# Attention b's first four query products moved from the head of the attention into the stage ahead of it

**Profile.** One profiled execution on the slowest core, in us unless ns is written; L12 is line 12 of the kernel. 1 busy time (PEld: TensorE's weight loads), 2 busy tenths in 40 slices (PEclk: granted clock), 3 DMA queues, 4 the chain that ended last, 5 costly groups with the idle time before them and its releaser, 6 DMA issues. The chain is left out here.

```text
span 770.2 us, 13259 instructions
## 1 busy us (share of the span) xinstructions
PE 675.7 (88%) x4948; PEld 471.3 (61%) x4948; DVE 482.8 (63%) x934; ACT 420.3 (55%) x866; POOL 137.0 (18%) x116
## 2 busy tenths in 40 slices
PE   3999889988688789869999999999999999487786
PEld 2655434434477648347777777767676877186675
DVE  4666788893866863365655565546564655865666
ACT  1556657785279532145556565646465645420794
POOL 4001211121223000004040312222222200521200
PEclk9999999999889999579999999999999999688798
DMA  3000200000480020000000101000000000000001
GB/s 123 1 2 3 83 30 2 3 3 1 111 308 1 21 65 1 17 21 19 10 20 2 28 2 28 2 14 15 16 14 15 14 2 1 1 0 1 1 1 55
DMA packets 11934, 20.33 MB, mean 26 GB/s; under 512 B 2688, under 2 KB 9088, under 8 KB 11744
## 3 DMA queue, kind: packets, MB, share of 16 engines
q1 hardware_dynamic: 11456, 18.64, 8.2%
q10 hardware_dynamic: 416, 0.85, 0.3%
HBM read 13.85 MB, written 1.05 MB: 19 GB/s over the span
## 5 line engine op out<-in xcount | busy, mean ns | idle before, releaser
L229 DVE TENSOR_REDUCE nmax<-banks 128x1 f32<-128x256 f32 (+7 forms) x128 | 96.5, 754 | 80.3 <-PE banks L182 79.7
L180 PE MATMUL banks<-k_hl,q_hl 128*128 128x512 f32 (+3 forms) x576 | 138.2, 367 | 6.6 <-DVE q_hl L1705 3.7
L255 ACT ACTIVATE prob_b<-banks,nmax 128x256 f32<-128x256 f32 (+7 forms) x128 | 94.9, 742 | 66.5 <-DVE nmax L229 65.0
L180 PEld LDWEIGHTS banks<-k_hl,q_hl 128*128 128x128 f32 x576 | 94.3, 191 | 34.3 <-issue 16.5
L761 DVE TENSOR_REDUCE nmp<-banks 128x2 f32<-128x1024 f32 (+3 forms) x96 | 87.8, 953 | 20.3 <-PE banks L650 14.1
L247 ACT ACTIVATE pT_b<-banks 128x512 f32<-128x512 f32 (+2 forms) x96 | 52.0, 542 | 70.7 <-PE banks L191 70.3
L191 PE MATMUL banks<-ident,prob_b 128*128 128x128 f32 x576 | 85.9, 276 | 0.3 <-ACT pT_b L247 0.3
L1713 POOL TENSOR_TENSOR swp<-swp,sin 64x1024 f32<-64x1024 f32 x14 | 33.3, 2376 | 272.8 <-DMA swp<-xn 272.8
L204 PE MATMUL banks<-pT_b,c_tok 128*64 128x128 f32 x1152 | 77.0, 278 | 0.6 <-DVE oT_b L237 0.5
L857 ACT ACTIVATE pT_a<-banks 128x512 f32<-128x512 f32 (+3 forms) x136 | 58.5, 482 | 29.5 <-PE banks L674 28.8
L204 PEld LDWEIGHTS banks<-pT_b,c_tok 128*64 128x64 f32 x1152 | 61.6, 136 | 11.1 <-issue 10.1
(11 more groups left out here) (249 smaller groups left out, 1162.7 us busy)
## 6 DMA issues: line engine op xcount, KB each, us to landing
swp<-xn SPq DMA_DIRECT2D x28, 128.0 KB, 2.3
wT<-in_w_heads_turned SPq DMA_DIRECT2D x1, 3072.0 KB, 12.8
w_ob<-in_L_attn_b_W_o SPq DMA_DIRECT2D x1, 2048.0 KB, 18.0
xn<-in_w_fc_turned SPq DMA_DIRECT2D x1, 1024.0 KB, 4.9
tok<-in_w_proj_turned SPq DMA_DIRECT2D x1, 1024.0 KB, 8.9
w_idx<-in_L_attn_b_W_idx SPq DMA_DIRECT2D x1, 1024.0 KB, 5.0
out<-x SPq DMA_DIRECT2D x8, 128.0 KB, 1.8
w_qkv<-in_L_attn_a_Wqkv ACTq DMA_DIRECT2D x1, 768.0 KB, 5.4
```

Of the source, the lines that this page charges most:

```text
L180: ins = pe.matmul(out, q, kk[:, c0:c0 + n], start=(m == 0), stop=(m == len(ps) - 1 and not last))
L229: dve.tensor_reduce(k.nmax[:, qt_of[i], units[u][0] * hu + j:units[u][0] * hu + j + 1], scores_of(i), AX.X, ALU.max, negate=True).then_inc ...
L255: act.activation(probs_of(i, 0, nk), scores_of(i), ACT.Exp, bias=k.nmax[:, qt_of[i], h:h + 1], accum_out=k.den[:, qt_of[i], h:h + 1]).then ...
```

**Starting point.**

| | before |
|---|---|
| median of 3 runs | 768.89 us (766.79 to 769.2) |
| the profiled execution | 771.93 us, its span 770.2 us |
| mean granted clock of TensorE | 0.937 |
| PE / PEld / DVE / ACT / POOL busy | 88% / 61% / 63% / 55% / 18% |

**Task.**

```python
c, cp = x @ W_c, x @ W_cp                       # 64 and 192 columns
q_c = (cp @ W_qc)                               # 16 heads of 128
k_c = (c @ W_kc)
q_r = _apply_rope(cp @ W_qr, cos, sin)          # 16 heads of 64
k_r = _apply_rope(x @ W_kr, cos, sin)           # shared by all heads
q, k = concatenate([q_c, q_r]), concatenate([k_c, k_r])
scores = einsum(q, k) / sqrt(D_K + D_R)         # causal mask
attn = softmax(scores) @ (c @ W_v)
# a small sparse attention: 8 index heads, the top 8 tokens of each by a gate
io = mean(softmax(sel @ W_sq @ (sel @ W_sk).T / sqrt(ID)) @ (sel @ W_sv) @ W_iout)
out = (attn + io) @ W_o
```

**Change tried.** The four first query products, their raw copies, swaps, cosine and rotary parts leave the head of attention b and stand in prepare_b, between the sparse steps 6 and 9. The head products of the heads 4 to 7 (a 1) keep their place behind sparse step 5; those of heads 8 to 15 (a 2, a 3) go behind the query products. The four products take the banks 0 to 5 in turn with the other jobs. Attention b opens with the splits alone. Buffers move to make room: the queries' rotary buffers are allocated before ffn 1, which uses them for w_qr and o_raw meanwhile, and the finish of attention b keeps its high weights in the place of aw1 and two eighths of its low parts in that of cp1 and cp1_lo. The method bodies product, raw, cosine, rope_first, hi_first and lo_first stay as they are.

```diff
     order = ([("vo", n) for n in range(8)] + [("a", 0)] + [("x", t) for t in range(NT)]
              + [("sparse", 1), ("k", 0), ("k", 1), ("cp", 0), ("sparse", 2), ("cp", 1), ("sparse", 3), ("cp", 2)]
-             + [("sparse", 4), ("cp", 3), ("sparse", 5), ("a", 1), ("sparse", 6), ("a", 2), ("sparse", 7), ("a", 3)]
-             + [("sparse", 8), ("c", 0), ("sparse", 9), ("sparse", 10)])
-    jobs = [x for x in order if x[0] != "sparse"]
+             + [("sparse", 4), ("cp", 3), ("sparse", 5), ("a", 1), ("sparse", 6), ("q", 0), ("q", 1), ("sparse", 7), ("q", 2)]
+             + [("sparse", 8), ("q", 3), ("sparse", 9), ("a", 2), ("c", 0), ("sparse", 10), ("a", 3)])
+    ring = [x for x in order if x[0] != "sparse"]
+    queries.banks = {i: n % 6 for n, (what, i) in enumerate(ring) if what == "q"}
+    jobs = [x for x in ring if x[0] != "q"]
+    bank_of = {x: n % 6 for n, x in enumerate(ring)}
...
+            queries.sync_first(sp)
...
+            def free(n):
+
+                if n >= 6 and ring[n - 6][0] == "q":
+                    pe.wait_ge(queries.s("q_raw"), ring[n - 6][1] + 1)
+                    pe.wait_ge(queries.s("q_cos"), ring[n - 6][1] + 1)
+                elif n >= 6:
+                    done(ring[n - 6])
+                    if ring[n - 6] in lo_jobs:
+                        pe.wait_ge(s("lo"), lo_jobs.index(ring[n - 6]) + 1)
+
+            def query(n, m):
+                free(n)
+                done(("a", 0))
+                done(("cp", 3))
+                pe.wait_ge(s("lo"), max(lo_jobs.index(x) for x in (("a", 0), ("cp", 2), ("cp", 3))) + 1)
+                queries.product(pe, m)
+
             def job(n, what, i):
                 b = k.ps[:, n % 6, :]
-                if n >= 6:
-                    done(jobs[n - 6])
-                    if jobs[n - 6] in lo_jobs:
-                        pe.wait_ge(s("lo"), lo_jobs.index(jobs[n - 6]) + 1)
...
-            for n, (what, i) in enumerate(jobs):
-                b = k.ps[:, n % 6, :]
+            for what, i in ring:
+                if (what, i) == ("q", 0):
+                    act.wait_ge(s("v_smax"), 1)
+                    act.activation(k.sprob[:, :], k.sprob[:, :], ACT.Exp, bias=k.scol[0:J, 0:1], accum_out=k.scol[0:J, 1:2])\
+                        .then_inc(s("exp"), 1)
+                if what == "q":
+                    queries.raw(act, i)
+                    continue
+                b = k.ps[:, bank_of[(what, i)], :]
...
             dve.tensor_reduce(k.scol[0:J, 0:1], k.sprob[:, :], AX.X, ALU.max, negate=True).then_inc(s("v_smax"), 1)
+            lo(("a", 1))
             dve.wait_ge(s("exp"), 1)
             c.step(dve.reciprocal(k.scol[0:J, 2:3], k.scol[0:J, 1:2]))
             dve.tensor_scalar(k.sprob[:, :], k.sprob[:, :], k.scol[0:J, 2:3], None, ALU.mult).then_inc(s("v_prob"), 1)
-            lo(("a", 1))
+            queries.cosine(dve, 0)
             sparse_done(7)
             dve.tensor_copy(k.chain[0:J, 0:IH], ps7[0:J, 0:IH]).then_inc(s("v_pm"), 1)
-            lo(("a", 2))
+            queries.cosine(dve, 1)
             sparse_done(8)
             dve.tensor_copy(k.chain[:, 8:8 + IH], ps6[:, 0:IH]).then_inc(s("v_m"), 1)
+            queries.cosine(dve, 2)
             sparse_done(9)
             dve.tensor_copy(k.chain[:, 16:16 + IH], ps7[:, 0:IH]).then_inc(s("v_io"), 1)
+            queries.rope_first(dve, 0)
+            queries.cosine(dve, 3)
             dve.wait_ge(s("khi"), 1)
             c.step(dve.tensor_tensor(k.k_lo[:, :], k.key[:, :], k.k_hi[:, :].bitcast(F32), ALU.subtract))
+            queries.rope_first(dve, 1)
+            lo(("a", 2))
+            queries.rope_first(dve, 2)
             sparse_done(10)
             dve.wait_ge(s("row_zero"), 1)
             for j in range(4):
                 last = c.start(dve.tensor_copy(k.row[32 * j:32 * j + 1, :], ps6[32 * j:32 * j + 1, 0:D]))
             c.wait(last)
+            queries.rope_first(dve, 3)
             lo(("a", 3))
...
-        return self.k.ps[:, m if m < 4 else 7, :]
+        return self.k.ps[:, self.banks[m] if m < 4 else 7, :]
...
-    def pe_first(self, pe):
-        for m in range(4):
-            self.product(pe, m)
-
     def dve_first(self, dve):
-        for m in range(4):
-            self.cosine(dve, m)
-            if m >= 2:
-                self.rope_first(dve, m - 2)
         for m in range(2):
             self.lo_first(dve, m)
 
     def act_first(self, act):
-        for m in range(4):
-            self.raw(act, m)
         for m in range(2):
             self.hi_first(act, m)
...
-        if i in (0, 1):
-            self.rope_first(dve, i + 2)
         if i in (2, 3):
             self.lo_first(dve, i)
...
-    def sync(self, sp):
-
+    def sync_first(self, sp):
         k, s = self.k, self.s
         for m, (h, half) in enumerate(self.FIRST):
...
+            k.qs = sb("qs", [P, 4, S], F32, b)
+            k.q1, k.swp = k.qs[:, 0:2, :], k.qs[:, 2:4, :]
+            k.qraw = k.xn[:, :, :].rearrange("p a b -> p (a b)").rearrange("p (a b) -> p a b", a=2)
+            queries = QueriesB(ctx, nc, k)
...
-                    k.w_qr = sb("w_qr", [P, 2, NH * DR], F32, f)
+                    k.w_qr = k.qs[:, 2:4, :]
+                    k.o_raw = k.qs[:, 0:2, :].rearrange("p a b -> p (a b)").rearrange("p (t d) -> p t d", d=D)
...
-            k.o_hi, k.o_lo = sb("o_hi_b", [P, 8, S], F32R, b), sb("o_lo_b", [P, 8, S], F32R, b)
+            k.o_hi, k.o_low = sb("o_hi_b", [P, 8, S], F32R, b), sb("o_lo_b", [P, 6, S], F32R, b)
+            k.o_lo = lambda g, sl: k.o_low[:, g, sl] if g < 6 else (k.cp1, k.cp1_lo)[g - 6][:, sl]
             k.row_all = sb("row_all", [P, D], F32, b)
-            k.wo_hi = sb("wo_hi_b", [P, 8, D], F32R, b)
+            k.wo_hi = k.aw1[:, :, :].rearrange("p a b -> p (a b)").rearrange("p (g d) -> p g d", d=D)
```

More of the change, by code:

```diff
@@ L102, in layer_stats, with attention @@
     chain.wait(last)
-def attention(nc, ctx, k, name, hu, passes, value, width, lag_short, pool_unit=None, extra=None):
-    s = Stage(ctx, nc, name)
+def attention(nc, k, s, hu, passes, value, width, lag_short, pool_unit=None, extra=None):
     units = [(g, qt) for g in range(NH // hu) for qt in range(NT)]
@@ L147, in attention @@
     if extra is not None:
-        extra.bind(s, steps, units)
+        extra.bind(steps, units)
     def even(n):
@@ L159, in _ @@
         def _(pe):
-            if extra is not None:
-                extra.pe_first(pe)
             for i in range(rounds):
@@ L1010, in lo @@
         eng.wait_ge(s("o_hi"), n + 1)
-        eng.tensor_tensor(k.o_lo[:, g, sl], k.oT[:, g, sl], k.o_hi[:, g, sl].bitcast(F32), ALU.subtract).then_inc(s(sem), 1)
+        eng.tensor_tensor(k.o_lo(g, sl), k.oT[:, g, sl], k.o_hi[:, g, sl].bitcast(F32), ALU.subtract).then_inc(s(sem), 1)
     with nc.Block() as block:
@@ L1029, in project @@
                     pe.wait_ge(s("x_new"), t - 1)
+                tokens = slice(t * P, (t + 1) * P)
                 for g in range(ng):
-                    for m, (o, w) in enumerate(((k.o_hi, k.wo_hi), (k.o_lo, k.wo_hi), (k.o_hi, k.wo_lo))):
-                        ins = pe.matmul(k.ps[:, 4 + t % 2, 0:D], o[:, g, t * P:(t + 1) * P], w[:, g, :],
+                    hi, lo = k.o_hi[:, g, tokens], k.o_lo(g, tokens)
+                    for m, (o, w) in enumerate(((hi, k.wo_hi), (lo, k.wo_hi), (hi, k.wo_lo))):
+                        ins = pe.matmul(k.ps[:, 4 + t % 2, 0:D], o, w[:, g, :],
                                         start=(g == 0 and m == 0), stop=(g == ng - 1 and m == 2))
@@ L1365, in gpsimd, with prepare_b @@
                 .then_inc(s("rope_cols"), 1)
-def prepare_b(nc, ctx, k, io):
+def prepare_b(nc, ctx, k, io, queries):
     s = Stage(ctx, nc, "pb")
@@ L1503, in _ @@
                     sparse(i)
+                elif what == "q":
+                    query(ring.index((what, i)), i)
                 else:
-                    job(at[(what, i)], what, i)
+                    job(ring.index((what, i)), what, i)
         @block.scalar
         def _(act):
-            for n, (what, i) in enumerate(jobs):
-                b = k.ps[:, n % 6, :]
+            for what, i in ring:
[7 more added lines that the diff above has]
+                b = k.ps[:, bank_of[(what, i)], :]
                 half = slice((i % 2) * BANK, (i % 2 + 1) * BANK)
@@ L1524, in _ @@
                     parts = [(k.c_tok[:, :, :].rearrange("p t n -> p (t n)"), b)]
[L1525 to L1528, removed]
                 if (what, i) == ("c", 0):
@@ L1531, in _ @@
                     act.activation(k.k_hi[:, :], k.key[:, :], ACT.Copy).then_inc(s("khi"), 1)
-                act.wait_ge(s("job"), n + 1)
+                act.wait_ge(s("job"), at[(what, i)] + 1)
                 for o, a in parts:
@@ L1546, in lo @@
                 what, i = name
-                b = k.ps[:, at[name] % 6, :]
+                b = k.ps[:, bank_of[name], :]
                 dve.wait_ge(s("job_out"), at[name] + 1)
@@ L1627, with __init__, bind @@
```

(24 more changed lines are left out.)

**After the run.** The edit saved 1.3% of the run time.

The changed kernel takes 757.79 us (median of 4 executions, 757.07 to 759.96) against 767.84 us (765.68 to 769.2): 10.05 us less, a ratio of 0.9873 with the 95% interval [0.9845, 0.9901]. The profiled execution took 757.57 us, its span is 755.8 us. TensorE's mean granted clock is 0.957, before it was 0.937; over all executions of the kernel before it lay between 0.936 and 0.951.

The account below looks back on a forecast made before the run. The prediction took the head of attention b as a chain with little overlap: 14.4 us leave, 4.5 come back in prepare_b, about 10 net, less 2 for the clock; likeliest 761.0 us, range 757.0 to 766.5.

Parts of the forecast that it names:

- the chain leaves the head: Head of attention b: products, raw copies, swaps, cosine and rotary parts go, two splits stay; some 14.4 us leave.
- prepare_b gets 4 to 5 us longer, by VectorE: End of prepare_b: VectorE's order ties the moved parts to swaps and row copies, so it ends 4 to 5 us later.
- the 8.3 us of cosine and rotary operations: VectorE in prepare_b: four cosine and four rotary parts, 12 operations of 0.69 us, 8.3 us added.
- The 2 us taken off: First scores of attention b: clock returns only at 335.5, an earlier start puts more at half clock; 2 us less gain.
- The way to the other side: Attention b: without dense products right ahead, clock stays 0.50 some 20 us; costs about 10 us, gives 769, no gain.
- The branch in which the clock falls at 305 as before: prepare_b: the four products cost 12.6 us at half clock; gain about 4 us, 765.
- the products fill idle stretches of both engines: prepare_b, 306 to 316 us: TensorE idle for 2.9 of 10 us, VectorE for 6.3, taking the moved work.

**Why the prediction was right in direction and range, and where its terms were off.**

The main cause of the 10.05 us is that a serial chain left the head of attention b: the stretch between the end of prepare_b and the first score fell from 16.70 us to 1.85, 14.85 less, and prepare_b grew by 5.07 us only, because VectorE and TensorE had room there. The schedule carries the gain and not the new places of the buffers: with the old schedule put back on the new buffers the kernel took 770.23 us, and from the head product of the heads 4 to 7 (a 1) to the first score 33.16 us as in the kernel before (33.06); with the change it is 23.28. A part of the 14.85 us was the price of the half clock at which the chain ran; how large it is, is taken up below.

That the chain leaves the head: forecast 14.4 us, measured 14.85. Right.

That prepare_b gets 4 to 5 us longer, by VectorE: measured 5.07, and VectorE ends it, 5.4 us behind TensorE's last matmul. Right in the engine and in the size; the 8.3 us of cosine and rotary operations were seen in the trace at 0.69 us each. The size is in part luck: the idle times that it was read from, 306 to 316 us of the kernel before, were taken at a clock of 0.50, and the change ran this work at 1.00.

The 2 us taken off because more scores would run at half clock: the reason was right, the term was mis-sized, with 1.3 us measured in its place. With the change the clock came back some 6.7 us behind the first score (0.85 was granted over 325 to 330 us), before some 3.6 us behind it, and from the first score to the last output attention b takes 325.6 us against 324.3. In the kernel with the old schedule on the new buffers the clock came back as late, some 6.9 us behind the first score (0.56 over 335 to 340), and the same stretch takes 325.7. Of the rest of the difference between the forecast 761.0 and the measured 757.8, 1.05 us is the median of the kernel before, which the forecast took as 768.89 and which came out as 767.84; what is left of it no single stretch of the traces shows.

The way to the other side, a clock that stays at 0.50 some 20 us into attention b: it was there for the first scores, with 0.50 from 320 to 325, but was back soon after (0.85 for 325 to 330). It cost the 1.3 us above and not 10.

The branch in which the clock falls at 305 as before, with a gain of only 4 us: in the change it did not fall there (1.00 from 296 to 313), so that its price was not measured in this order. With only the rotary parts put back in the head, one execution shows 0.50 from 294 to 307, over the first of the four products, and the first score 24.64 us behind a 1, 1.4 us later than the change; that kernel took 758.1 us.

How much of the gain is the clock: with the four products made once more in prepare_b, unread, and the chain left in the head, the clock held, and the chain from its first product to the first score shrank from 16.4 to 11.1 us. From a 1 to the first score that kernel takes 28.63 us, 4.4 less than before, and the move takes off another 5.4. The 4.4 us are no upper bound for the clock, for that kernel also carries the unread products, 6.9 us of TensorE's time. Its executions with the change's own mean clock, 0.957, took 764.1 to 764.7 us, those of the change with 0.957 took 757.1 to 758.0, 7 us less. Over all its executions it took 767.57 us, 0.9985 [0.9957, 1.0013] of the time before: without the move, no gain. The executions of the kernel before give an estimate from the other side: they went from 771.9 us at a mean clock of 0.936 to 763.6 us at 0.950, with 99 and 76 us at half speed (twice the missing share of the clock times the span), so that each us less at half speed went with 0.37 us less time; a straight line through all 44 of them gives 0.28. Carried on to the 65 us at half speed of the change, these are estimates of 759.5 and 761.6 us, 2 and 4 us above the change. So at the same mean clock the move is worth something between 2 and 7 us and the clock the rest; how the gain divides stays open. The Trainium skill, "TensorE: Matmul & The Clock Gate", section "Terms", puts the price of a slow clock at the throttled time times the missing share of the pulses; for half speed that is an estimate of 0.5 us for each us. The executions of the kernel before, with 0.28 to 0.37 us, lie below it.

What the prediction did not see is that the place within prepare_b counts. It let the products fill idle stretches of both engines, and did not ask how early they must come. With the head products of heads 8 to 15 ahead of them the kernel took 766.54 us (0.995 of the time before, and 0.9968 when run again): most of the gain gone. In an execution of that order of 763.9 us the first query product starts 8.65 us behind a 1, in the change 2.19. Late products hand VectorE its 8.3 us late, and it ends the stage: TensorE is idle while VectorE works through cosine parts, rotary parts and row copies, and the first score comes 4.3 us later than in the change. The clock had fallen there for a part of the products. Four unread products ahead of them held it at 1.00, and that kernel took 770.89 us; but this alone does not clear the clock, for the unread products pushed the first real one back to 13.40 us behind a 1. What speaks for the place is that from the first real product to the first score both take the same, 18.94 us at 1.00 and 18.97 with the clock down for a part. A longer fall does cost: in an execution of the late order with 0.50 through all four products (774.21 us) the two stretches took 12.05 and 21.97 us, and the first score came 34.02 us behind a 1, no earlier than before the change. How the loss of this order divides between place and clock over all its executions stays open.

What stays open too: in the change's own order no execution was traced with the clock at half speed through all four products.

**What to carry to other kernels.**

Work at the head of a stage that is a chain over several engines can give back most of its length when its inputs are ready earlier and the engines of the stage before have gaps (14.85 of 16.70 us here, for 5.07 us of a longer stage before); the price is read from the engine that ends that stage, here VectorE and not TensorE. Put the first link of such a chain as early as its inputs allow, ahead of independent work of the same engine, so that the slow engines behind it can start: with head products ahead of it the same work kept at most 4 us of 10. Before a gain is put down to the overlap or to the clock, hold the clock without moving the work, and count what the work that holds it costs by itself.

**What the runs showed of the hardware.**

TensorE's clock was at 0.50 through 12 us in which TensorE was busy without a gap (316 to 328 in the kernel before), and in another kernel it came back during the second query product of four (3.15 us for the first product, 1.7 to 1.8 us for the last two). The head product a 1 took 2.00 us in the change and 3.68 us, at 0.50, with the rotary parts put back in the head, with the same instructions up to there. One trace of a kernel is therefore one course of the clock among several. The executions of the kernel before went from 763.6 us, with a mean clock of 0.950, to 771.9 us, with 0.936; that the clock is all of this difference is not shown.
